# Layer 0's two-tile product kept in f0's PSUM bank, and one ScalarE operation moved down a place

## The diff under test

`mult4` writes its product into f0, over the operand that it has read from there, instead of into z4p. The rounding to z04 and the subtraction `low0` read the product from f0. f0 of the odd tile therefore waits for the subtraction (`lo0_done`) instead of the multiplication, and the loads of the next pair of tiles wait for the multiplication instead of the subtraction. In ACT's list, the first `high` of layer 1 stands ahead of `fixed0` in every step, no longer behind it.

```diff
@@ load_pair (SyncE)
                 if model >= 2:
-                    sp.wait_ge(lo0_done, used)
+                    sp.wait_ge(mult4_done, used)
@@ fixed0 (ACT)
                 if model % 2 == 1:
-                    act.wait_ge(mult4_done, t + 1)
+                    act.wait_ge(lo0_done, t + 1)
                 nc.scalar.activation(f0[:, :], x4[:, model % 2, :], ACT.Copy).then_inc(f0_done, 1)
@@ body (ACT)
-                    nc.scalar.activation(z04[:, :], z4p[:, :], ACT.Copy).then_inc(hi0_done, 2)
+                    nc.scalar.activation(z04[:, :], f0[:, :], ACT.Copy).then_inc(hi0_done, 2)
+                if mt >= 0:
+                    high(t, mt, 1)
                 if model + 1 < TILES:
                     fixed0(i + 1, model + 1)
                 if mt >= 0:
-                    high(t, mt, 1)
                     high(t, mt, 2)
@@ body (DVE)
                 def mult4():
                     dve.wait_ge(f4_done, i + 2)
-                    nc.vector.tensor_tensor(z4p[:, :], z4p[:, :], f0[:, :], ALU.mult).then_inc(mult4_done, 2)
+                    nc.vector.tensor_tensor(f0[:, :], z4p[:, :], f0[:, :], ALU.mult).then_inc(mult4_done, 2)
                 def low0():
                     dve.wait_ge(hi0_done, i + 2)
-                    nc.vector.tensor_tensor(z04[H:P, :], z4p[H:P, :], z04[H:P, :].bitcast(F32), ALU.subtract).then_inc(lo0_done, 2)
+                    nc.vector.tensor_tensor(z04[H:P, :], f0[H:P, :], z04[H:P, :].bitcast(F32), ALU.subtract).then_inc(lo0_done, 2)
```

## The computation

```python
def _cin_layer(h, x0, W, b):
    z = jnp.einsum('bhd,bmd->bhmd', h, x0).reshape(bsz, H * M, d)
    out = jnp.einsum('bcd,oc->bod', z, W) + b[None, :, None]
    return jax.nn.relu(out)
...
out0 = _cin_layer(inputs, inputs, W0, b0)          # inputs: B x 32 x 64
next_hidden, direct0 = out0[:, :64, :], out0[:, 64:, :]
direct1 = _cin_layer(next_hidden, inputs, W1, b1)
z = jnp.sum(jnp.concatenate([direct0, direct1], axis=1), axis=-1)
h = jnp.maximum(jnp.concatenate([z, dense_ctx], axis=1) @ W_top1 + b_top1, 0.0)
h = jnp.maximum(h @ W_top2 + b_top2, 0.0)
y = h @ W_top3
```

## Where the time went without the edit

| | |
|---|---|
| time, median of 3 (lowest to highest) | 1053.46 us (1052.99 to 1057.51) |
| profiled execution, its own time | 1056.61 us, span 1054.8 us |
| granted clock, mean | 0.989 |
| PE busy | 1013.3 us (96%) |
| DVE busy | 977.3 us (93%) |
| ACT busy | 905.4 us (86%) |
| POOL busy | 904.5 us (86%) |
| chain that ended last | PE 84%, DVE 4%, POOL 3%, issue, DMA, ACT, SPq 2% each |

### One profiled run, no edit

How to read it: one execution, slowest core, us unless ns; L and a number is a source line. 1 busy time by engine, 2 the same in 40 slices (tenths; PEclk the granted TensorE clock), 3 DMA queues, 4 the chain that set the end, 5 groups by cost and what they waited for, 6 DMA issues and landing times.

```text
span 1054.8 us, 16824 instructions
## 1 busy us (share of the span) xinstructions
PE 1013.3 (96%) x3582; PEld 672.3 (64%) x3582; DVE 977.3 (93%) x755; ACT 905.4 (86%) x2642; POOL 904.5 (86%) x514
## 2 busy tenths in 40 slices
PE   4489999999999999999999999999999999999998
PEld 2156766766666676667667666766766676676673
DVE  4489999999999999999999999999999999999970
ACT  2469898898889889888988988898898889889972
POOL 5098999999999999999999999999999999997880
PEclk8799999999999999999999999999999999999999
DMA  7798988888898888889887888988788898888610
GB/s 218 232 308 306 314 301 287 272 276 265 288 311 305 273 276 280 263 289 312 303 271 275 283 266 288 312 302 268 282 282 263 293 311 305 278 270 294 199 48 1
DMA packets 101715, 283.96 MB, mean 269 GB/s; under 512 B 16497, under 2 KB 33649, under 8 KB 85186
## 3 DMA queue, kind: packets, MB, share of 16 engines
q1 hardware_dynamic: 96642, 279.53, 78.5%
q0 software_dynamic: 4096, 4.20, 1.6%
q10 hardware_dynamic: 960, 0.03, 0.1%
HBM read 241.77 MB, written 8.39 MB: 237 GB/s over the span
## 4 chain that ended last, share of the span: by engine, by line
PE 84%; DVE 4%; POOL 3%; issue 2%; DMA 2%; ACT 2%; SPq 2%; POOLq 0%; ACTq 0%; DVEq 0%
PE out L654 53%; PE out L615 18%; PE out L632 9%; POOL z_lo L346 3%; DVE z L531 2%; PE out L621 1%; DMA z4p<-x_dram 1%; SPq L250 1%; DVE z_lo L514 1%; DVE zv L531 1%; PE f L676 1%; POOL emb L326 1%; DMA emb<-in_tables,idx 0%; DVE z1x L531 0%; ACT junk L415 0%
## 5 line engine op out<-in xcount | busy, mean ns | idle before, releaser
L346 POOL TENSOR_TENSOR z_lo<-z,z_hi 128x1024 fp32r<-128x1024 f32 x320 | 759.1, 2402 | 87.4 <-ACT z_hi L427 81.3
L531 DVE TENSOR_TENSOR z<-s,f 128x2048 f32<-128x2048 f32 (+1 forms) x192 | 369.9, 1926 | 1.0
L654 PE MATMUL out<-z_hi,w_hi 128*128 128x512 f32 x896 | 358.7, 400 | 4.2 <-POOL z_lo L346 4.1
L654 PE MATMUL out<-z_lo,w_hi 128*128 128x512 f32 x896 | 354.3, 395 | 0.0
L654 PE MATMUL out<-z_hi,w_lo 128*128 128x512 f32 x896 | 354.1, 395 | 0.0
L427 ACT ACTIVATE z_hi<-z 128x2048 fp32r<-128x2048 f32 (+1 forms) x192 | 318.6, 1659 | 32.4 <-DVE z L531 32.1
L615 PE MATMUL out<-z,w0x 128*128 128x512 f32 x512 | 236.3, 605 | 19.4 <-ACT junk L408 13.7
L654 PEld LDWEIGHTS out<-z_hi,w_hi 128*128 128x128 f32 x896 | 168.5, 188 | 69.2 <-POOL z_lo L346 17.7
L654 PEld LDWEIGHTS out<-z_lo,w_hi 128*128 128x128 f32 x896 | 168.4, 188 | 40.7
L654 PEld LDWEIGHTS out<-z_hi,w_lo 128*128 128x128 f32 x896 | 168.5, 188 | 40.0 <-issue 0.7
L429 ACT ACTIVATE z_hi<-zv 128x1024 fp32r<-128x1024 f32 x128 | 134.1, 1048 | 50.9 <-DVE zv L531 50.1
(11 more groups left out here) (67 smaller groups left out, 521.0 us busy)
## 6 DMA issues: line engine op xcount, KB each, us to landing
s<-x_dram SPq DMA_DIRECT2D x128, 1024.0 KB, 8.0
s<-x_dram SPq DMA_DIRECT2D x128, 512.0 KB, 5.6
hid<-hid SPq DMA_DIRECT2D x128, 256.0 KB, 6.4
x<-x_dram SPq DMA_DIRECT2D x64, 256.0 KB, 3.9
x_dram<-emb SPq DMA_DIRECT2D x64, 128.0 KB, 4.0
x4p<-x_dram SPq DMA_DIRECT2D x128, 64.0 KB, 2.5
z4p<-x_dram SPq DMA_DIRECT2D x128, 64.0 KB, 2.3
emb<-in_tables,idx_now POOLq DMA_INDIRECT x120, 5.4
```

Source lines behind the costliest of these rows:

```text
L346: nc.gpsimd.tensor_tensor(z1_lo[:, s, :, :], z1[:, k, :, :], z1_hi[:, s, :, :].bitcast(F32), ALU.subtract).then_inc(lo_pool_done, 1)
L531: nc.vector.tensor_tensor(dst, s1[:, mt % 2, j:j + n, :].unsqueeze(2).broadcast_to([P, n, 2, N]), f1[:, :, :].unsqueeze(1).broadcast_to([P ...
L654: last = nc.tensor.matmul(out1[:, model % 2, :], w[:, s, h, :], z[:, s, h, :], start=False, stop=(j == C1 - 1 and h == 1 and n == 2))
```

## Timing with the edit

Faster: a run takes 1.0% less time than it did.

| | before | after |
|---|---|---|
| time, median of 10 (lowest to highest) | 1055.81 us (1052.93 to 1057.63) | 1044.18 us (1040.92 to 1049.07) |
| ratio, 95% interval | | 0.9900 (0.9889 to 0.9911) |
| span of the profiled execution | 1054.8 us | 1042.3 us |

The kernel became 1.0% faster, 10.6 us by the ratio (0.0100 x 1055.8); the two medians lie 11.6 us apart. The forecast was 1042 us with a range of 1037 to 1049 us. It was reckoned from the 1053.5 us of the first three executions; over ten the kernel before took 1055.8 us.

A forecast was written before the change was run, and what follows sets the result against it. TensorE and VectorE were both taken to be at their limit, TensorE alone after the change; 9.7 us in the steady part plus the sooner start made about 11.5 us, 1053.5 - 11.5 = 1042 us, range 1037 to 1049 us.

The forecast's parts named there:

- The step on the stall: Layer 0's small subtraction on VectorE waits for GpSimd; with the product in f0 it falls from 2.59 to 0.69 us every time.
- The gain in the steady part: From 102.43 to 947.60 us, 55 tiles take TensorE 15.19 us each instead of 15.37 us: 9.7 us less.
- The step on why VectorE was late: VectorE, at its limit, holds TensorE back by 0.18 us a tile; the change takes 1.9 us off VectorE for two tiles.
- The term for the start: At the start, f0's 0.60 us copy precedes GpSimd's first rounding; with the order turned, that rounding starts 1 to 2 us sooner.
- f0 of the odd tile comes later: The odd tile's later f0 has several microseconds before VectorE reads it, so it costs nothing.
- one way to a slower kernel, 1069 us: Subtraction keeps its stall, f0 comes half a microsecond late per pair, some 16 us; chance of over 0.5% slower 0.04.

## Looking back

### Why the prediction was right, and which of its steps were not

**The main cause.** The small subtraction of layer 0 had both operands in SBUF and was held while a subtraction of GpSimd ran: it took 2.59 us in the middle, 0.69 us of it work. In all but the first three of its 32 times it came while the last of the three subtractions that GpSimd runs back to back was under way, and it ended 0.55 to 0.56 us after that one. Whether it would have got through between two of the three no run shows. Since GpSimd's next block waited for what VectorE made after it, the two engines and ScalarE ran in a loop of 30.77 us for two tiles, 0.4 us over the 30.37 us that TensorE needs. With the product in PSUM the subtraction takes 0.70 us and no longer waits for GpSimd; the loop is open, and TensorE runs at its own pace. The proof is the kernel that changes the product's place alone, with ScalarE's order left as it was: ratio 0.9913 (0.9900 to 0.9927), against 0.9900 (0.9889 to 0.9911) for the whole change. Conversely, one extra subtraction with both operands in SBUF made the changed kernel 1075.45 us, and the same with one operand in PSUM left it at 1044.25 us. In that last kernel the next pair's loads wait for the small subtraction, as in the kernel before, so the sooner loads are no part of the gain.

The Trainium skill says in "SBUF — State Buffer", section "Who interferes with whom": "A DVE instruction with two SBUF inputs contends with a GpSimd instruction that reads SBUF", and in its section "Summary: rules for kernel authors" that the second one to issue is blocked until the first finishes. This case's traces agree: the added subtraction took 2.15 us with both operands in SBUF and 0.69 us with one in PSUM.

**The step on the stall was right.** The forecast was that the subtraction falls to 0.69 us every time; it takes 0.694 to 0.697 us in all 32.

**The gain in the steady part was right, 9.7 us forecast, 9.9 us measured.** (The forecast wrote it as 55 x 0.18 us, which is 9.9; its 9.7 is 845.17 - 55 x 15.19.) It was taken from TensorE itself: 15.19 us a tile where VectorE had been ahead, 15.37 us on average. After, a tile takes 15.187 us. Reading the floor from a stretch of the same trace was what made the number good, and it did not depend on how VectorE held TensorE back.

**The step on why VectorE was late was wrong.** It was said that VectorE is at its limit and behind by 0.18 us a tile, so that the 1.9 us saved count as work taken from it. VectorE's 99.1% was in part the stall itself, which the record counts as busy. Put 0.69 us of more work ahead of the stall, and the kernel before takes the same time (ratio 1.0012, 0.9998 to 1.0026); put it behind the stall, and it takes 1.93% longer. Making the subtraction 0.49 us shorter, by the order of ScalarE's list alone, gave nothing either (0.9997, 0.9986 to 1.0009), though by the forecast's reckoning those 0.25 us a tile were more than the 0.18 us by which VectorE was behind. That reckoning gave the right time because the change removed the whole hold; for this part of it, it failed. What counted was that the subtraction tied VectorE to the end of GpSimd's block, not how long it stood.

**The term for the start was too large, as far as the runs can tell.** 1 to 2 us were forecast, and the sum used 1.8 us, from f0's copy, which stood ahead of the first rounding for GpSimd. The changed order alone gave 0.3 us, with an interval from 1.5 us faster to 0.9 us slower. For the whole change 0.7 us are left for it by the ratio (10.6 - 9.9, with 1.2 us to either side) and 1.7 us by the medians, so its size there is open. The traces show why such a term is hard to hold. With the product's place alone, and f0's copy still ahead of the rounding, GpSimd began its first subtraction at 50.92 us, as soon as with the whole change (51.06 us) and 2.3 us sooner than in the kernel before (53.24 us). With the order alone it began at 50.10 us, 0.96 us sooner than with the whole change, yet TensorE's first tile of the steady stretch began at 100.04 us against 100.05 us. GpSimd stood still again at step 4 (4.03 us before, 3.63 us after), and a sooner start can vanish there. How much is chance of the 2.4 us by which the steady stretch began later in the trace of the kernel before (102.43 us against 100.05 us) was not settled. The forecast of 1042 us against the measured 1044.18 us differs by its base: it started from 1053.5 us, where ten executions gave 1055.8 us, and the medians lie 11.6 us apart where 11.5 us were forecast.

**That f0 of the odd tile comes later cost nothing, as forecast.** In the kernel with the product's place alone, f0's copy stands ahead of the rounding and waits for the subtraction. ScalarE waited 38.2 us in all there in the steady part, and TensorE's 55 tiles took 835.26 us, the same as with the whole change. The forecast named one way to a slower kernel, 1069 us: the subtraction keeps its stall and f0, behind it, comes late. It needed the stall to remain, which it did not.

### What to carry to other kernels

Look at the spread of one instruction's durations: 0.69 us at best and 2.59 us in the middle is a wait that the profile books as busy, and here it ended with another engine's instruction. Moving one of its SBUF operands into a PSUM bank that was free at that moment, the bank of an operand just consumed, removed it. Before pricing such a stall by its length, follow what its end releases: if it closes a loop with the engine that it waits for, the loop's excess over the bottleneck's own pace is what can be won, here 0.4 us for two tiles and not 1.9 us. Work put ahead of the stall cost nothing here (0.69 us for two tiles), and the same work behind it cost in full.

### What the runs showed of the hardware that was not expected

The hold goes both ways. In the kernel before, GpSimd's copy of indices, next after its block of three, took 0.64 to 0.69 us where the VectorE subtraction had been held, and 0.17 to 0.20 us elsewhere; after the change it never took more than 0.21 us. In one pair the held subtraction ended at 515.36 us and the copy, which had begun at 514.73 us, at 515.40 us. That fits a copy that stood behind the held subtraction.

TensorE's busy time did not show its losses: 839.88 us of 840 us before, with 3010 matmuls in the record, and 840.00 us after, with 3047. Only the pace of the tiles did.

The two forms of the subtraction, both operands in SBUF or one in PSUM, cost the same when nobody is in the way: 0.69 us and 0.70 us. The Trainium skill, "VectorE: DVE Perf Modes", section on the TRN2 errata, gives (N+151)/0.96 ns for a float32 `tensor_tensor` add, which is 691 ns for 512 columns. The subtraction here agrees, with 689 ns from SBUF and 694 to 697 ns with one operand in PSUM.
